# Causal mask and row maximum in the fourth attention layer: a fused VectorE scan replaced by mask matmuls and a paired reduction

### Which function is being tuned?

```python
def _L3_attn_ref(x, Wq, bq, Wk, bk, Wv, bv, Wc, bc):
    NUM_HEADS = 16
    B, S, E = x.shape
    H = NUM_HEADS
    d = E // H
    q = (x @ Wq + bq).reshape(B, S, H, d)
    k = (x @ Wk + bk).reshape(B, S, H, d)
    v = (x @ Wv + bv).reshape(B, S, H, d)
    att = jnp.einsum('bihd,bjhd->bhij', q, k) * (1.0 / np.sqrt(d).astype(np.float32))
    causal = jnp.tril(jnp.ones((S, S), dtype=bool))
    att = jnp.where(causal[None, None, :, :], att, -jnp.inf)
    att = jax.nn.softmax(att, axis=-1)
    y = jnp.einsum('bhij,bihd->bihd', att, v).reshape(B, S, E)
    return y @ Wc + bc
```

### Which lines change?

The pass of VectorE per head (mask, scale, extreme, copy to SBUF) goes. Four bf16 matmuls, identity times mask, add the mask in PSUM to the last 128 keys of each head. VectorE takes the negated maximum of a pair of heads in one reduction, and multiplies the two results by the scale. ScalarE takes the exponential straight from PSUM, with the scale in the activation, into a scratch buffer, so a score step now waits for the exponentials of the buffer that it writes. The mask in SBUF and its preparation go.

```diff
--- before.py
+++ after.py
@@ -2502,10 +2502,9 @@
     k.off = k.sums_end
     first = [k.alloc([4, 512]) for _ in range(4)]
     XT, QT, KT, V = (list(two) for two in zip(first, second))
-    XB, ON = ([k.alloc([512]) for _ in range(2)] for _ in range(2))
-    SR, MASK = [k.alloc([512]) for _ in range(4)], k.alloc([512])
+    JK, XB, ON = ([k.alloc([512]) for _ in range(2)] for _ in range(3))
     OT = [k.alloc([4, P]) for _ in range(2)]
-    SM = k.alloc([2, 4, 16])
+    SM = k.alloc([2, 5, 16])
     k.l3x_off = (k.off + 7) // 8 * 8
     k.l3x = [k.alloc(shape) for shape in ([4, 512], [P], [1], [2, 512])]
     k.tern = [k.alloc([8192], BF16) for _ in range(2)]
@@ -2571,10 +2570,12 @@
                 keys = t4 * P + P
                 pe.wait_ge(act, "q", 4 * b + m)
                 pe.wait_ge(act, "k", 4 * b + m)
-                s = [S.take("s", n, j, by=((dve, "tt", 4 * n + 2 * j + 1),)) for j in range(2)]
+                s = [S.take("s", n, j, by=((act, "e", 4 * n + 2 * j + 1),)) for j in range(2)]
                 for g in range(4):
-                    t = k.mm(s[g // 2][:, g % 2, 0:keys], QT[b % 2][heads[g], m, t4 * P:t4 * P + P], KT[b % 2][heads[g], m, 0:keys],
-                             True, True)
+                    k.mm(s[g // 2][:, g % 2, 0:keys], QT[b % 2][heads[g], m, t4 * P:t4 * P + P], KT[b % 2][heads[g], m, 0:keys],
+                         True, False)
+                for g in range(4):
+                    t = k.mm(s[g // 2][:, g % 2, keys - P:keys], k.idb, k.mq, False, True)
                     if g % 2:
                         t.then_inc(*pe.done("s", n, g // 2))
             elif what == "back":
@@ -2613,10 +2614,11 @@
                 act.wait_ge(dve, "own", i - 2)
                 for g in range(4):
                     h = 4 * m + g
-                    s = SR[g][:, 0:keys]
-                    act.wait_ge(dve, "tt", 4 * n + g)
-                    nc.scalar.activation(s, s, ACT.Exp, bias=SM[:, i % 2, 0, h:h + 1], scale=-1.0,
-                                         accum_out=SM[:, i % 2, 1, h:h + 1]).then_inc(*act.done("e", 4 * n + g))
+                    act.wait_ge(dve, "bias", n, g // 2)
+                    act.wait_ge(act, "e", 4 * n + g - 2)
+                    nc.scalar.activation(JK[g % 2][:, 0:keys], S.of("s", n, g // 2)[:, g % 2, 0:keys], ACT.Exp,
+                                         bias=SM[:, i % 2, 0, h:h + 1], scale=SC, accum_out=SM[:, i % 2, 1, h:h + 1]).then_inc(
+                        *act.done("e", 4 * n + g))
             elif what == "back":
                 act.wait_ge(pe, "on", n)
                 act.wait_ge(pe, "y", n - 2)
@@ -2625,9 +2627,6 @@
     def vector():
         dve.wait_ge(dma, "early_bv", stage="l2ffn")
         dve.wait_ge(dve, "x", NT - 1, stage="l2ffn")
-        nc.vector.tensor_copy(MASK[:, 3 * P:4 * P], k.mq).then_inc(*dve.done("mask"))
-        dve.wait_ge(pool, "mask0")
-        dve.wait_ge(dve, "mask")
         for what, n in order():
             if what == "v":
                 b, t4 = divmod(n, 4)
@@ -2639,13 +2638,14 @@
                 keys = i % 4 * P + P
                 if i >= 2:
                     dve.wait_ge(act, "e", 16 * (i - 2) + 4 * m + 3)
-                for g in range(4):
-                    h = 4 * n + g
-                    dve.wait_ge(pe, "s", n, g // 2)
-                    dve.wait_ge(act, "e", h - 4)
-                    nc.vector.tensor_tensor_reduce(SR[g][:, 0:keys], S.of("s", n, g // 2)[:, g % 2, 0:keys], MASK[:, 512 - keys:512],
-                                                   -SC, 3.0e38, ALU.add, ALU.min, SM[:, i % 2, 0, 4 * m + g:4 * m + g + 1]).then_inc(
-                        *dve.done("tt", h))
+                for j in range(2):
+                    h = 4 * m + 2 * j
+                    dve.wait_ge(pe, "s", n, j)
+                    nc.vector.tensor_reduce(SM[:, i % 2, 4, h:h + 2], S.of("s", n, j)[:, :, 0:keys], AX.X, ALU.max, negate=True
+                                            ).then_inc(*dve.done("mx", n, j))
+                    dve.wait_ge(dve, "mx", n, j)
+                    nc.vector.tensor_scalar(SM[:, i % 2, 0, h:h + 2], SM[:, i % 2, 4, h:h + 2], SC, None, ALU.mult).then_inc(
+                        *dve.done("bias", n, j))
             elif what == "own":
                 s, r, m = (SM[:, n % 2, j, :] for j in (1, 2, 3))
                 dve.wait_ge(act, "e", 16 * n + 15)
@@ -2668,7 +2668,6 @@
     def gpsimd():
         pool.wait_ge(dma, "early_bo", stage="l2ffn")
         pool.wait_ge(dve, "x", NT - 1, stage="l2ffn")
-        nc.gpsimd.memset(MASK[:, 0:3 * P], 0.0).then_inc(*pool.done("mask0"))
         for what, n in order():
             if what == "out":
                 pool.wait_ge(dve, "z", n - 2)
```

### What does the profiler show before the change?

One profiled execution on the slowest core, in us unless ns is written; L12 is line 12 of the kernel. 1 busy time (PEld: TensorE's weight loads), 2 busy tenths in 40 slices (PEclk: granted clock), 3 DMA queues, 4 the chain that ended last, 5 costly groups with the idle time before them and its releaser, 6 DMA issues.

```text
span 5127.8 us, 65483 instructions
## 1 busy us (share of the span) xinstructions
PE 4467.1 (87%) x22744; PEld 2365.1 (46%) x22744; DVE 2998.9 (58%) x5723; ACT 1684.2 (33%) x3306; POOL 1697.6 (33%) x1861
## 2 busy tenths in 40 slices
PE   7996888899999758887999888849999999798688
PEld 6773222244445543554333333325555555343466
DVE  5885777678876986884555565642332333456622
ACT  1112676622113324664222222212112111355432
POOL 1224222000115863552011112455555554211511
PEclk9997999999998678999999999879999999899899
DMA  4330000010000002000012010118999996400000
GB/s 139 98 93 15 2 2 2 35 55 1 0 0 1 1 10 113 2 1 29 25 29 61 25 45 27 26 29 209 245 233 238 217 224 129 143 1 17 3 15 19
DMA packets 154390, 327.66 MB, mean 64 GB/s; under 512 B 25841, under 2 KB 39665, under 8 KB 152498
## 3 DMA queue, kind: packets, MB, share of 16 engines
q1 hardware_dynamic: 106370, 222.50, 13.4%
q0 software_dynamic: 46976, 100.56, 10.1%
q10 hardware_dynamic: 720, 0.40, 0.0%
HBM read 377.91 MB, written 79.30 MB: 89 GB/s over the span
## 4 chain that ended last, share of the span: by engine, by line
PE 64%; DVE 17%; ACT 6%; POOL 5%; issue 4%; DMA 3%; SPq 0%; DVEq 0%; ACTq 0%; POOLq 0%
PE ps L205 59%; PE ps L210 4%; DVE arena L867 2%; ACT arena L2406 2%; ACT arena L841 1%; DVE ps L1386 1%; DVE ps L1409 1%; DMA moe_y<-arena 1%; DVE arena L2432 1%; POOL moe_slots L2133 1%; DVE arena L248 1%; ACT arena L834 1%; ACT arena L1771 1%; DVE arena L1378 1%; DVE arena L2448 1%
## 5 line engine op out<-in xcount | busy, mean ns | idle before, releaser
L205 PE MATMUL ps<-arena 128*128 128x512 f32 (+14 forms) x18488 | 3918.9, 455 | 369.3 <-ACT arena L1786 50.6
L205 PEld LDWEIGHTS ps<-arena 128*128 128x128 f32 (+3 forms) x18488 | 1842.2, 165 | 2250.2 <-issue 1199.9
L210 PE MATMUL ps<-arena 128*128 128x128 f32 (+2 forms) x3232 | 421.1, 270 | 253.3 <-DVE arena L266 54.7
L210 PEld LDWEIGHTS ps<-arena 128*128 128x128 f32 (+2 forms) x3232 | 344.0, 140 | 425.0 <-issue 200.4
L2891 POOL DMA_INDIRECT moe_y<-arena x191 | 304.9, 1596 | 303.6 <-DVE arena L2860 236.4
L256 POOL TENSOR_SCALAR arena<-arena 128x1 f32<-128x1 f32 x160 | 52.7, 330 | 925.1 <-DVE arena L250 922.4
L2406 ACT ACTIVATE arena<-ps 128x1024 f32<-128x1024 f32 (+3 forms) x256 | 166.2, 701 | 576.2 <-PE ps L205 576.2
L867 DVE TENSOR_REDUCE arena<-ps 128x2 f32<-128x1024 f32 x256 | 303.8, 1218 | 85.9 <-PE ps L205 85.1
L2432 DVE TENSOR_REDUCE arena<-ps 128x2 f32<-128x256 f32 (+3 forms) x256 | 198.8, 819 | 260.4 <-PE ps L205 260.4
L2843 DVE SCALAR_TENSOR_TENSOR arena<-ps,arena 128x128 f32<-128x128 f32 x382 | 103.5, 312 | 411.8 <-ACT arena L2830 409.9
L841 ACT ACTIVATE arena<-ps 128x512 f32<-128x512 f32 x512 | 277.6, 597 | 129.2 <-PE ps L205 126.6
(11 more groups left out here) (312 smaller groups left out, 3939.8 us busy)
## 6 DMA issues: line engine op xcount, KB each, us to landing
arena<-in_L_ffn_gu SPq DMA_DIRECT2D x191, 768.0 KB
arena<-in_L_ffn_dn SPq DMA_DIRECT2D x191, 256.0 KB
arena<-in_L_ffn_dn SPq DMA_DIRECT2D x191, 128.0 KB
arena<-in_L_ffn_w SPq DMA_DIRECT2D x64, 256.0 KB
moe_y<-arena SPq DMA_DIRECT2D x34, 256.0 KB
arena<-in_L_ffn_w_gate SPq DMA_DIRECT2D x32, 256.0 KB
arena<-in_L_ffn_w_up SPq DMA_DIRECT2D x32, 256.0 KB
arena<-in_L_ffn_w_down SPq DMA_DIRECT2D x32, 256.0 KB
```

What stands on the lines that cost most here:

```text
L205: return self.nc.tensor.matmul(out, lhsT, rhs, start=start, stop=stop, skip_group_check=True)
L210: return self.nc.tensor.transpose(out, in_, ident[0:n, 0:n])
```

### What were the times without the change?

| | |
|---|---|
| time, median of 3 runs | 5122.36 us (5121.9 to 5129.01) |
| profiled execution | 5129.01 us, span 5127.8 us |
| PE busy | 4467.1 us (87%) |
| DVE busy | 2998.9 us (58%) |
| ACT busy | 1684.2 us (33%) |
| POOL busy | 1697.6 us (33%) |
| the stage of the change | about 4425 to 4720 us of the span |

### What did the forecast say?

TensorE was taken to set the stage's end, busy 20.00 of 20 us in three of four batches. Masks 14 us plus longer buffer hold 6 us gave 5122 + 20 = 5142 us, range 5129 to 5158, chance 0.77 for slower by over 0.2%.

### Faster or slower?

The kernel now needs 0.59% more time.

The changed kernel takes 5156.13 us (median of 4 runs, 5150.18 to 5162.22), the kernel before 5122.3 us: +33.8 us. The ratio is 1.0059, with a 95% interval from 1.0047 to 1.0072. It is slower, and inside the forecast range. The ratio stands for 30 us, less than the difference of these medians; the median of all 26 runs of the changed kernel on record is 5152.6 us.

The account below looks back on a forecast made before the run.

Parts of the forecast that it names:

- The masks: Four bf16 mask matmuls behind each of 64 score steps on TensorE: 0.22 us a step, 14 us, nearly all on the path.
- The longer hold of the score buffers: Last batch: buffers held 2.8 us instead of about 1.4 at 512 keys; 1.5 us per query tile, 6 us (0 to 15).
- VectorE's work stays even and costs nothing: Two scans of 686 ns become one reduction of 1217 ns and a multiplication of about 175 ns; no term in the sum.
- The rival, that the masks fit into gaps and the time stays at 5126 us: Masks fill row-group gaps, shorter VectorE work and cheaper PSUM reads repay the hold; within 5 us; chance 0.19 for within 0.2%.

### Why was the prediction right in direction and range, and which step failed?

The main cause of the slowdown is that three costs of about 10 us each add up, where the prediction had two and took the third for nothing. The stage grew from 277.3 to 308.2 us. With only the mask matmuls added to the kernel before it was 287.5 us; with only the later release of the score buffers 288.0 us; with both 298.2 us, which is their sum; the rest, 10.0 us, is the swap of VectorE's pass per head for a paired reduction and a small multiplication, with the exponential read from PSUM. In the last of the four batches up to 5.3 of its 15.2 us go with a lower TensorE clock that came with the waits.

**The masks: right in place and sign, somewhat too large.** The forecast was 14 us, 0.22 us in each of 64 steps, nearly all on the path. Alone they cost 10.2 us in the stage and 11.3 us in the time: 0.19 us a step in the three batches that TensorE nearly fills (busy 217.20 of 224.00 us before the change; the 20.00 of 20 us was one window of them), and 1.1 us in all in the last batch. Two things made the 14 us too many: 0.22 us a step was a little high, and the last batch ran at a higher clock with the masks (1.00 against 0.97), which gave back up to 1.6 us.

**The longer hold of the score buffers: right place, too small.** The forecast was 6 us, in the last batch, with 0 to 15 possible. Releasing the buffers only after the exponentials, with all else as before, cost 9.9 us there and 0.9 us in the three batches. In the third batch, with projections between the score steps, nothing was lost (75.89 us in both), as forecast. In the last batch the loop is closed at each of the neighbouring steps: in the changed kernel matmuls, 0.96 us of reduction, 0.17 us of multiplication and two exponentials of 0.58 us follow one another, 3.76 us a step at 384 keys, of which TensorE idles 2.06 us. What the estimate of 1.5 us a tile left out is at least the clock. Its granted share over the last batch was 0.97 before, 0.89 with the later release alone and 0.90 in the changed kernel; its two levels are 1.2 and 2.4 GHz. Taking away all that the low level can have cost, the later release alone costs 4.5 us there, an estimate from 53.30 x 0.97 and 63.17 x 0.89; the other 5.4 us are at most what the low clock added. In the changed kernel TensorE was busy for 3.24 of 6.0 us, and the next 6 us show a clock of 0.63:

```profile
4716.00:4722.00 6.00, 3.24 (x20) 1.32 (x18) 4.68 (x8) 3.66 (x13) 0.88 (x1) 1.00 0.00 0
4722.00:4728.00 6.00, 3.42 (x22) 1.26 (x23) 2.16 (x4) 3.91 (x13) 0.00 (x0) 0.63 0.00 0
```

By the clock alone at most 5.3 us of the last batch's 15.2 us are such slower matmuls (68.54 x 0.10 less 53.30 x 0.03), an upper bound, since a lower clock costs nothing while TensorE waits. The Trainium skill, "TensorE: Matmul & The Clock Gate", Part 1 on the clock gate, says that the clock depends on how busy TensorE has recently been. The rows agree with that.

**VectorE's work stays even and costs nothing: the step that failed.** The forecast gave the swap no term in its sum. The durations were right: a reduction of 1.22 us and a multiplication that mostly takes 0.17 us. Yet the swap cost 10.0 us of the stage. ScalarE's part was harmless, as its exponential of 512 keys took 686 ns from PSUM and 710 ns from SBUF. But the multiplication stands alone between reduction and exponential, it reads and writes SBUF only, and it stalls while GpSimd works on SBUF. In 14 of 128 cases it took 0.27 to 1.05 us, each ending within 0.04 us of the end of a GpSimd addition of 1.27 us. With that addition moved to another time, all 128 took 0.17 us, and the third batch, at a clock of 1.00, fell from 80.98 to 79.52 us, where masks and late release without the swap gave 78.93. So there 1.46 of the swap's 2.05 us are this stall; over the three batches it is 3.6 to 5.3 of 5.8 us, as part of the fall measured there may be the clock. The pass that it replaced, which reads the scores from PSUM, showed nothing like it (at most 0.692 us at 512 keys, also beside the same additions). The Trainium skill says in "SBUF — State Buffer", Who interferes with whom, that VectorE in one of its two-port modes, which a `tensor_scalar` can enter, contends with GpSimd, and that whoever issues first gets the shared pair of ports for the whole instruction while the other "fully blocks"; the trace agrees in the direction that it shows, the later multiplication waiting out the earlier addition. In the last batch the swap costs 4.3 us, up to 1.7 us of it by the clock (0.90 against 0.92). The rest is in line with its longer way to the first exponential in each loop (at 384 keys 0.96 + 0.17 us against one pass of 0.56 us), but this was argued from durations and not isolated, and how much the four stalls there cost is open: with the addition moved the batch took 71.2 us in place of 68.5, at a clock of 0.86.

**The rival, that the masks fit into gaps and the time stays at 5126 us: did not happen.** The masks alone make the kernel slower by a ratio of 1.0021 (1.0011 to 1.0030), and the 24 ns that ScalarE saves per exponential of 512 keys did not repay the longer hold.

The forecast of 20 us was 11 us short of the stage's 30.9, of which the swap is 10. That its two terms came out together near the 20.9 us measured for them is in part luck: 14 and 6 us were forecast, 10.2 and 10.7 measured, and the errors nearly cancel. It is luck too that 5156 us is inside the range, which was made wide for the hold and not for the swap: it ended at 5158.

### What carries over to other kernels?

A tiny operation put between two engines costs its latency and whatever can block it, not its busy time: look in the trace for what another engine does in that moment, above all GpSimd beside a multiplication of VectorE from SBUF to SBUF. A buffer that is held until a later consumer is free where other work lies between its uses and closes a loop where none does; so read the release in the stretch with the least other work. Work added to TensorE or taken from it can also move its clock: read the granted clock beside every length, and compare stretches at the same clock before a gain or a loss is put down to the change.

### What did the runs show of the hardware that was not expected?

- A multiplication of 128x2 on VectorE, 0.17 us otherwise, lasted up to 1.05 us beside a GpSimd addition of 128x512, and ended with it. Four that had started up to 0.02 us ahead of such an addition took 0.17 us.
- Three pairs of kernels differ by the mask matmuls alone, and in the last batch the granted clock was higher with them each time: 1.00 against 0.97 on the kernel before, 0.92 against 0.89 with the later release, 0.90 against 0.82 in the changed kernel. In the last pair the batch with more work was even shorter, 68.5 against 71.7 us. With one trace of each this is a tendency and not a rule.
